# Moving VectorE's scaling of the preceding units' sums between the two rounding differences of the last two units

### Which function is being tuned?

```python
t = _to_tokens(x)
t = t + _L3_ffn_ref(_ln_t(t), ...)      # the last mixture of experts
x = _from_tokens(t, x)

def _L3_ffn_ref(x, w1, b1, w2, b2, wg, bg):
    ...
    combine = jnp.einsum('tke,tk->te', onehot, gate_w)      # the weights of the two chosen experts
    h = jax.nn.relu(jnp.einsum('td,edf->etf', xf, w1) + b1[:, None, :])
    y = jnp.einsum('etf,efd->etd', h, w2) + b2[:, None, :]
    out = jnp.einsum('etd,te->td', y, combine)              # 8 experts, d = 128, f = 256
```

### What was edited?

In VectorE's list, each of the units 42 to 47 had both of its `low` calls followed by `scale` of the unit two before; `scale(46)` and `finish(47)` came at the end. For units 46 and 47 the order is now written out: `scale(44)` stands between the two `low` calls of unit 46, `scale(45)` between unit 46 and unit 47, and `scale(46)` between the two `low` calls of unit 47. The number of instructions, their operands and the lists of the other engines are the same.

```diff
-            for n in range(5 * E + 2, UNITS):
+            for n in range(5 * E + 2, UNITS - 2):
                 for f in range(2):
                     low(n, f)
                 scale(n - 2)
+            low(UNITS - 2, 0)
+            scale(UNITS - 4)
+            low(UNITS - 2, 1)
+            scale(UNITS - 3)
+            low(UNITS - 1, 0)
             scale(UNITS - 2)
+            low(UNITS - 1, 1)
             finish(UNITS - 1)
```

### What did one profiled run look like?

The page is one execution under the profiler, slowest core; times in us unless marked ns, Lnnn a source line. Parts: engine busy times, 40 slices in busy tenths (PEclk is TensorE's granted clock), DMA queues, the critical chain, the costliest instruction groups (busy, mean ns, idle before and its releaser), DMA issues.

```text
span 405.0 us, 5142 instructions
## 1 busy us (share of the span) xinstructions
PE 381.8 (94%) x1667; PEld 275.9 (68%) x1667; DVE 262.8 (65%) x570; ACT 290.2 (72%) x516; POOL 153.3 (38%) x126
## 2 busy tenths in 40 slices
PE   8899889989999999999999999999999999988992
PEld 2588666444647677777787767877777768655782
DVE  1846356974241875496864995757957497677774
ACT  5352345935121877987989889999899998887881
POOL 3370000820067629030476773121233366332343
PEclk9999999999699999999999999999999999999997
DMA  7950000000000042903020013043030002120231
GB/s 248 462 188 1 2 0 2 1 0 0 2 1 0 2 136 76 385 30 105 28 52 26 2 50 82 28 144 115 4 129 28 27 26 80 53 78 0 105 109 51
DMA packets 10731, 28.90 MB, mean 71 GB/s; under 512 B 1086, under 2 KB 2238, under 8 KB 10448
## 3 DMA queue, kind: packets, MB, share of 16 engines
q1 hardware_dynamic: 10704, 28.58, 20.3%
HBM read 27.95 MB, written 0.62 MB: 71 GB/s over the span
## 4 chain that ended last, share of the span: by engine, by line
PE 65%; DVE 16%; ACT 15%; issue 3%; POOLq 0%; POOL 0%; ACTq 0%; DVEq 0%
PE ps L421 16%; PE ps L422 15%; PE ps L423 15%; ACT hidh L1064 4%; ACT ps L1065 4%; PE ps L428 3%; PE ps L722 2%; PE ps L433 2%; DVE hidl L1426 2%; PE ps L661 2%; ACT rstd L951 1%; DVE bot L1343 1%; ACT rstd L953 1%; PE ps L444 1%; DVE small L1342 1%
## 5 line engine op out<-in xcount | busy, mean ns | idle before, releaser
L1426 DVE TENSOR_TENSOR hidl<-ps,hidh 128x512 fp32r<-128x512 f32 x160 | 108.2, 686 | 52.8 <-ACT ps L1065 51.2
L392 POOL TENSOR_TENSOR x<-x,parts 128x512 f32<-128x512 f32 x43 | 55.9, 1301 | 151.1 <-DVE parts L1436 99.7
L421 PE MATMUL ps<-xh,wh_all 128*128 128x512 f32 x160 | 74.3, 465 | 2.2 <-DVE hidl L1426 1.7
L1064 ACT ACTIVATE hidh<-ps,par 128x512 fp32r<-128x512 f32 x96 | 68.2, 710 | 8.4 <-PE ps L423 6.4
L421 PE MATMUL ps<-hidh,wh_all 128*128 128x512 f32 (+1 forms) x162 | 64.3, 397 | 4.1 <-DVE hidl L1426 3.8
L1065 ACT ACTIVATE ps<-ps,par 128x512 f32<-128x512 f32 x96 | 65.5, 682 | 0.0
L422 PE MATMUL ps<-hidh,wl_all 128*128 128x512 f32 (+1 forms) x162 | 63.4, 391 | 0.0
L422 PE MATMUL ps<-xh,wl_all 128*128 128x512 f32 x160 | 63.4, 396 | 0.0
L423 PE MATMUL ps<-hidl,wh_all 128*128 128x512 f32 (+1 forms) x162 | 63.1, 390 | 0.0
L423 PE MATMUL ps<-xl,wh_all 128*128 128x512 f32 x160 | 63.0, 394 | 0.0
L382 POOL TENSOR_TENSOR wl_all<-wa,wh_all 128x512 fp32r<-128x512 f32 x40 | 51.2, 1297 | 3.5
(11 more groups left out here) (252 smaller groups left out, 591.4 us busy)
## 6 DMA issues: line engine op xcount, KB each, us to landing
scores_all<-rows_scratch SPq DMA_DIRECT2D x48, 256.0 KB, 3.3
wa<-in_moe SPq DMA_DIRECT2D x2, 4096.0 KB, 16.3
wa<-in_moe SPq DMA_DIRECT2D x1, 2048.0 KB, 9.2
dft_x<-in_dft_x SPq DMA_DIRECT2D x1, 640.0 KB
dft_o<-in_dft_o SPq DMA_DIRECT2D x1, 640.0 KB
w<-in_w_bottom SPq DMA_DIRECT2D x1, 576.0 KB, 7.2
w<-in_w_out SPq DMA_DIRECT2D x1, 576.0 KB, 8.9
cst<-in_consts SPq DMA_DIRECT2D x1, 512.5 KB, 8.0
```

Source lines behind the costliest of these rows:

```text
L392: pool.tensor_tensor(half(x, h), half(x, h), parts[:, n % 2, :], ALU.add).then_inc(s["state_added"], 1)
L421: pe.matmul(o, wh, xhi, start=start, stop=False)
L1064: act.activation(hidh[:, n % 2, f, :], sums, func, bias=bias).then_inc(s["hidden_hi_act"], 1)
L1426: dve.tensor_tensor(hidl[:, n % 2, f, :], bank(sums_bank(n, f)), f32(hidh[:, n % 2, f, :]), ALU.subtract).then_inc(s["hidden_lo"], 1)
```

### How long did it take before?

| what | value |
|---|---|
| median of three runs | 405.79 us (405.54 to 407.99) |
| span of the profiled execution | 405.0 us |
| TensorE (PE) busy | 381.8 us (94%) |
| ScalarE (ACT) busy | 290.2 us (72%) |
| VectorE (DVE) busy | 262.8 us (65%) |
| GpSimd (POOL) busy | 153.3 us (38%) |
| line 1426, `low`, all 160 | 108.2 us, mean 686 ns |
| line 392, GpSimd's sum, all 43 | 55.9 us, mean 1301 ns |

### What did the forecast say?

TensorE was taken as busiest over the span, but the end as waiting for GpSimd's sums; closing work 2.45 us earlier, the rest shifting with it: 405.79 - 2.45 = 403.3 us, range 402.5 to 404.7 us.

### Faster or slower?

Change in run time: -0.54%.

| | before | after |
|---|---|---|
| median of 22 runs each, taken together | 405.74 us (403.83 to 408.30) | 402.92 us (401.56 to 406.26) |
| ratio to before, 95% interval | | 0.9946 (0.9927 to 0.9965) |
| span of the profiled execution | 405.0 us | 400.5 us |

The ratio is a gain of (1 - 0.9946) x 405.74 = 2.2 us (1.4 to 3.0). Two executions in the experiments at a far lower mean granted clock of TensorE (468.53 us at 0.751 and 427.30 us at 0.845) are left out of every ratio. The profiled spans lie 4.5 us apart, which is more than the change can claim: the first difference of unit 46 already starts 2.11 us earlier in the trace of after (390.44 against 392.55 us), before the order of the two kernels differs.

A forecast was written before the change was run, and what follows sets the result against it.

The forecast's parts named there:

- 2.45 us: Start of unit 47's closing work on VectorE: near 398.4 instead of 400.85 us, 2.45 us earlier.
- The tie of the two conditions: Before unit 47's closing work: GpSimd's last sum and TensorE's last first-half product both end at 398.3 us.
- The term that was mis-sized: On VectorE: a scaling occupies its place for 0.84 us (394.48 to 395.32), delaying the difference behind it.
- the forecast 0.1 us: First difference of unit 47 on VectorE: moved only about 0.1 us by unit 45's scaling going ahead of it.
- the forecast 0.29: Last difference on VectorE, behind unit 46's scaling: starts at 396.94 instead of 396.65 us; TensorE's product ends 0.29 us later.
- The other side: Late weights of unit 46: its scaling holds up the last difference by up to 2.2 us, ending at 406.0 us.
- the 396.1 us: Start of unit 46's scaling on VectorE, put at 396.1 us, after the TensorE matmul it needs ends at 395.96.

### Why was the prediction right, and which of its terms were off?

**The main cause.** The closing work of unit 47 on VectorE (`finish`) waited for two sums of 1.31 us that GpSimd ran one behind the other, because VectorE scaled their inputs (`scale` of units 45 and 46) only after its last rounding difference (`low`). The change takes the first sum out of the second's way (it was done 0.19 us before the second started) and starts the second earlier. From the first difference of unit 46 to the closing work the trace shows 8.30 us before and 5.96 us after, 2.34 us less, where 2.45 us had been forecast. With VectorE's old order but GpSimd's two sums cut to one column each, that stretch fell to 6.53 us: 1.77 us of it were GpSimd's work. With the new order the same cut changed nothing (5.99 us): GpSimd's sums no longer hold the end.

**Both halves of the move are needed for the whole gain.** With units 44 and 45 scaled early and unit 46 put back, the stretch was 6.96 us; with unit 46 ahead of the last difference and units 44 and 45 late, 6.98 us. Either alone gains 1.3 us, by one trace each. The times (1.3 us faster with an interval of 0.2 to 2.4, and 2.1 us with 1.3 to 3.0) agree with that but are too wide to tell a half from the whole. The halves do not add up to 2.7 us, mainly since TensorE takes over as the last condition once 2.34 us are gained: by an estimate from the trace, GpSimd's last sum alone would have let the closing work start 0.24 us earlier (396.07 + 0.09 = 396.16 instead of 396.40 us).

**The time.** Forecast were 403.3 us and a range of 402.5 to 404.7; the median is 402.92 us, with a ratio of 0.9946 (0.9927 to 0.9965), or 2.2 us. The medians lie 2.8 us apart, more than the ratio and the trace bear out; the mean granted clock of TensorE differs from run to run, and that can shift a median. At one and the same mean clock, 0.997, four runs of before (measured beside the experiments) took 403.89 to 404.40 us (mean 404.13) and three of after 401.56 to 401.91 us (mean 401.76): 2.4 us. At 0.988, three of before took 406.96 to 407.16 us and four of after 404.87 to 405.13 us: 2.0 us. The comparison is rough, since the mean takes in the idle end of the span, where the clock is low too: 0.50 from 400 us on in the profiled execution of before. The 2.34 us of the trace lie between the two.

**The tie of the two conditions.** The prediction had the ends of GpSimd's last sum and of TensorE's first half of the last product fall at the same moment, 5.75 us after the first difference of unit 46. Measured were 5.63 and 5.83 us. So TensorE now ends the wait, by 0.20 us; that GpSimd does not is borne out by the short sums, which left the stretch as it was.

**The term that was mis-sized: what a scaling costs the difference behind it.** The price of the change is that the last difference stands behind the scaling of unit 46. For that scaling the prediction took 0.84 us, the distance from a scaling to the next difference in the trace of before. That distance was ScalarE's pace, not the scaling's: ScalarE wrote the values of that difference from 394.57 to 395.22 us, and the difference started at 395.32. Hence the early scaling of unit 45 did not push the first difference of unit 47 by the forecast 0.1 us either (2.78 us after the first difference of unit 46, against 2.77 before). Behind the scaling of unit 46 the distance was 1.00 us, with 0.25 us in which the trace shows nothing that VectorE waited for. That 0.84 came as near as it did was luck, since it measured another wait. Since that scaling also started sooner than assumed, 0.04 us behind TensorE's product instead of 0.14, the last difference came 0.36 us late instead of the forecast 0.29.

The Trainium skill, "PSUM — Partial Sum Buffer", section "Engine vs sequencer instructions", says that VectorE's queue is strictly first in, first out. The trace agrees: the last difference had its values at 394.44 us and still started only at 394.90, behind the scaling that the list puts ahead of it.

**The other side did not come.** As the strongest risk the prediction named expert weights of unit 46 that arrive late and hold its scaling, and with it the last difference, by up to 2.2 us. The scaling started 0.04 us behind the product it needs, so nothing but TensorE held it. The trace of before could have ruled the risk out: the transfer of these weights (line 304) was issued at 389.70 us, and the last such transfers landed 3.0 to 3.5 us after their issue, so by 393.2 us, well ahead of the 396.1 us at which the prediction had the scaling start. The 2.2 us were read a little high as well: they had the scaling of unit 46 start at 397.99 us in the kernel before, 0.74 us after that of unit 45, but the row of 1.40 us for the two puts it at 397.91.

### What carries over to other kernels?

When an engine's last work waits for a helper's sums, look at how late the helper's inputs were made: two sums that each fit into the pipeline's pace (one per 2.77 us here) queue at the end if the producer keeps its lag of two units to the last. Taking the lag up a unit earlier is worth a helper's operation, until the next condition ends last; read that one from the trace first, because it caps the gain. A distance between two rows of an engine is the cost of the first only if the second was not waiting for another engine.

### What did the runs show of the hardware that was not expected?

In the last microseconds of the kernel with unit 46 scaled early and unit 45 late, TensorE waited 1.44 us for the last difference, and after it had started again the granted clock fell. Timeline of TensorE, then stretches of that trace:

```profile
395.38 0.39 PE L421 MATMUL ps<-hidh,wh_all 128*128 128x256 f32 x1 [1.44 <-DVE hidl L1426]
...
396.47 0.41 PE L421 MATMUL ps<-hidh,wh_all 128*128 128x256 f32 x1
396.68 0.41 PE L422 MATMUL ps<-hidh,wl_all 128*128 128x256 f32 x1
...
394.00:395.00 1.00, 0.00 (x0) 0.00 (x0) 1.00 (x2) 0.00 (x0) 0.99 (x1) 1.00 0.00 0
395.00:396.00 1.00, 0.62 (x4) 0.62 (x5) 0.33 (x1) 0.00 (x0) 0.92 (x2) 0.92 0.03 8
396.00:397.00 1.00, 1.00 (x7) 1.00 (x5) 0.28 (x1) 0.00 (x0) 0.63 (x1) 0.50 0.00 0
```

From 396 us on the granted clock is 0.50, the lower of its two levels (1.2 of 2.4 GHz), and products of 256 columns start 0.21 us apart. In the changed kernel TensorE waited 0.99 us at the same place, kept the full clock, and started them 0.12 us apart. That the wait brought the fall is not shown: with unit 46's scaling put back, TensorE's last product ended at 396.10 us and the granted clock was still 1.00 between 398 and 399 us. The fall cost nothing here, since GpSimd still ended last.

Over the whole program the scatter goes with the granted clock: the changed kernel's runs took 401.56 to 402.28 us at mean clocks of 0.997 and above, and 405.55 to 406.26 us at 0.984. That is more than the change is worth, so a single pair of runs, or of traces, can show twice the gain (4.5 us between the two profiled spans) or none.

What the 0.25 us between the scaling of unit 46 and the last difference are stays open. They stand with and without GpSimd's full sum, and are not there when the scaling of unit 45 runs directly ahead of that of unit 46 (the last difference then starts 0.67 us after it).
